# Graph-convolution token loop: frames cut as 64 and 11 nodes, four quarters' short ends mixed in shared 32-row tiles, layer-1 results in two PSUM banks by turns

**Profile.** One profiled execution on the slowest core, in us unless ns is written; L12 is line 12 of the kernel. 1 busy time (PEld: TensorE's weight loads), 2 busy tenths in 40 slices (PEclk: granted clock), 3 DMA queues, 4 the chain that ended last, 5 costly groups with the idle time before them and its releaser, 6 DMA issues. The chain is left out here.

```text
span 1548.8 us, 63953 instructions
## 1 busy us (share of the span) xinstructions
PE 1488.9 (96%) x22603; PEld 1157.1 (75%) x22603; DVE 1392.2 (90%) x3311; ACT 1224.3 (79%) x2912; POOL 1332.9 (86%) x1309
## 2 busy tenths in 40 slices
PE   7499999999999999999999999999895999999998
PEld 7477777777777777777777777777784888888887
DVE  6389999999999999999999999999878999999998
ACT  3388888888888888888888888888345777877776
POOL 2289999999999999999999999999677888888887
PEclk9999999999999999999999999999986999999999
DMA  5300000000000000000000000001020000000001
GB/s 118 101 9 8 8 7 7 7 8 8 8 8 7 7 8 8 8 8 7 7 8 8 8 8 7 7 7 26 9 54 22 0 0 0 0 0 0 0 0 41
DMA packets 21671, 21.68 MB, mean 14 GB/s; under 512 B 12254, under 2 KB 19342, under 8 KB 21271
## 3 DMA queue, kind: packets, MB, share of 16 engines
q1 hardware_dynamic: 19482, 19.28, 4.7%
q0 software_dynamic: 1120, 1.44, 0.4%
q10 hardware_dynamic: 1044, 0.64, 0.2%
HBM read 14.43 MB, written 6.92 MB: 14 GB/s over the span
## 5 line engine op out<-in xcount | busy, mean ns | idle before, releaser
L727 DVE SCALAR_TENSOR_TENSOR y<-ps,negb,abar 128x375 f32<-128x375 f32 x820 | 459.0, 601 | 20.9 <-PE ps L622 2.1
L600 PE MATMUL ps<-AThi,y0hi 64*128 64x150 f16 (+1 forms) x4920 | 446.0, 218 | 4.1 <-POOL y0lo L678 3.9
L600 PE MATMUL ps<-ATlo,y0hi 64*128 64x150 f16 (+1 forms) x4920 | 446.1, 214 | 0.0
L600 PE MATMUL ps<-AThi,y0lo 64*128 64x150 f16 (+1 forms) x4920 | 445.8, 215 | 0.0
L678 POOL TENSOR_TENSOR y0lo<-y_whole,y0hi 128x384 f16<-128x384 f32 x410 | 375.8, 917 | 43.1 <-issue 14.9
L692 POOL TENSOR_TENSOR y<-y 128x370 f32<-128x370 f32 x410 | 400.9, 978 | 0.9 <-DVE y L727 0.8
L1307 POOL TENSOR_TENSOR rs<-var,expo 128x8 f32<-128x8 f32 x180 | 313.5, 1753 | 54.1 <-DVE var L1374 54.1
L648 ACT ACTIVATE y0hi<-ps 128x384 f16<-128x384 f32 x410 | 217.8, 531 | 149.5 <-PE ps L582 145.0
L622 PE MATMUL ps<-z_whole,W1s 128*128 128x375 f32 x820 | 313.6, 504 | 0.0
L657 ACT ACTIVATE z_whole<-ps 128x375 f32<-128x375 f32 x615 | 293.2, 535 | 0.8 <-PE ps L600 0.7
L734 DVE TENSOR_REDUCE pooledT<-y 128x380 f32 (+1 forms) x410 | 223.1, 545 | 51.7 <-POOL y L692 51.4
(11 more groups left out here) (190 smaller groups left out, 2476.4 us busy)
## 6 DMA issues: line engine op xcount, KB each, us to landing
z_static<-z_rows SPq DMA_DIRECT2D x410, 18.0 KB
xs<-in_x_v SPq DMA_DIRECT2D x5, 720.7 KB, 9.5
z_rows<-zp SPq DMA_DIRECT2D x10, 240.0 KB
h_rows<-h SPq DMA_DIRECT2D x16, 96.0 KB, 1.8
h2r<-h_rows SPq DMA_DIRECT2D x6, 256.0 KB, 2.6
out<-h2r SPq DMA_DIRECT2D x6, 256.0 KB, 2.3
z_rows<-zp POOLq DMA_DIRECT2D x5, 240.0 KB, 3.0
h<-in_txt SPq DMA_DIRECT2D x1, 512.0 KB, 4.7
```

The source lines that it names most:

```text
L600: last = nc.tensor.matmul(ps[:, Z1B + 2 * p + j, f0 * V:f0 * V + w], y[rows, par, p, t * C:(t + 1) * C], a[rows, BAND0[t]:BAND0[t] + w], s ...
L727: nc.vector.scalar_tensor_tensor(y1[:, par, 2 * p + i].rearrange("p f v -> p (f v)"), ps[:, Y1B[p][i], 0:GV], negb1[:, 0:1], abar[:].rearr ...
```

**Old kernel.**

- time, median of 3 runs: 1547.32 us (1545.96 to 1547.57)
- span of the profiled execution: 1548.8 us
- busy share of the span: TensorE, VectorE, ScalarE, GpSimd: 96%, 90%, 79%, 86%
- granted TensorE clock from 100 to 1050 us: 1.00 of full speed
- costliest groups: `weigh` on VectorE, `halve` on GpSimd: 459.0 us, 400.9 us
- mix products on TensorE (three groups of 4920): 446.0, 446.1 and 445.8 us

**Reference program.**

```python
B, T, V = (64, 64, 75); DIMS = [3, 128, 128, 64]

def _layer(x, A, W, b, g, be, m, v, relu):
    x = jnp.einsum('btvc,co->btvo', x, W)
    x = jnp.einsum('uv,btvo->btuo', A, x)
    x = x + b
    x = (x - m) * (g * jax.lax.rsqrt(v + EPS)) + be
    if relu:
        x = jax.nn.relu(x)
    return x
x = _layer(x, A, W0, b0, g0, be0, m0, v0, relu=True)
x = _layer(x, A, W1, b1, g1, be1, m1, v1, relu=True)
x = _layer(x, A, W2, b2, g2, be2, m2, v2, relu=False)
return x.mean(axis=2)
...
h = _L0_tok_ref(...)
h = jnp.concatenate([h, txt], axis=1)
h = h + _L0_attn_ref(_layernorm(h, axis=-1), ...)
h = h + _L0_ffn_ref(_layernorm(h, axis=-1), ...)   # 30 rounds of layer norm and a 64x64 product
```

**Modification.** A frame is no longer cut where the chunks of 64 happen to fall. Its first 64 nodes form a main chunk that only touches that frame (75 columns); its last 11 nodes go with those of the other frames into 32-row tiles, one tile for each quarter: 11 rows of each of two frames and half of the middle frame, so two such tiles per quarter (225 columns each) hold all five frames. The four quarters' 32-row tiles use the four row groups of the array. The tiles are mixed first, both of them, and start the sum in PSUM; the main chunks add to it. `setup` stores its product in this order, and its padding is now zeroed in SBUF rather than PSUM.

The layer-1 results use banks 6 and 7 by turns: the two late quarters of the turn before, then the two split quarters of this turn. A split product therefore waits until `weigh` has read the late result from the same bank. `pool_nodes` becomes one sum over the two early quarters of a turn and the two late ones of the turn before, and stands ahead of the late `weigh`. ScalarE evicts two high parts and one whole value, then layer 0's second call, then the two late whole values.

```diff
-                def mix(it, par, p, last_one):
...
-                    for t in range(CHUNKS):
-                        f0, w = SPAN[t]
-                        for y, a in ((y0hi, AThi), (y0hi, ATlo), (y0lo, AThi)):
-                            for j in range(2):
-                                rows = slice(HALF * j, HALF * j + HALF)
-                                last = nc.tensor.matmul(ps[:, Z1B + 2 * p + j, f0 * V:f0 * V + w],
-                                                        y[rows, par, p, t * C:(t + 1) * C], a[rows, BAND0[t]:BAND0[t] + w],
...
+                    def main(p, f):
+                        call, t = divmod(f + 1, 3)
+                        for n, (y, a) in enumerate(parts(call, p * HC + t * C)):
+                            for i in range(2):
+                                rows = slice(HALF * i, HALF * i + HALF)
+                                last = nc.tensor.matmul(ps[:, Z1B + 2 * p + i, f * V:(f + 1) * V], y[rows], a[rows, 0:V],
+                                                        start=False, stop=(f == GF - 1 and n == 2), skip_group_check=True)
+                        return last
+
+                    def rest(half):
+                        c0 = V + half * RESTW
+                        for n, (y, a) in enumerate(parts(0, half * HC)):
+                            for q in range(QUART):
+                                rows = slice(TAIL * q, TAIL * q + TAIL)
+                                nc.tensor.matmul(ps[:, Z1B + q, REST_F0[half] * V:REST_F0[half] * V + RESTW], y[rows], a[rows, c0:c0 + RESTW],
+                                                 start=(half == 0 and n == 0), stop=False, skip_group_check=True, tile_position=(TAIL * q, 0))
+
+                    pe.wait_ge(y0lo_by_dve, it * 2 + 1)
+                    pe.wait_ge(y0lo_by_pool, it * 2 + 1)
+                    if late(it, 1):
+                        pe.wait_ge(z1f_done, it * 3)
+                    for half in range(2):
+                        rest(half)
+                    for p in range(2):
+                        for f in range(2):
+                            main(p, f)
+                    pe.wait_ge(y0lo_by_dve, it * 2 + 2)
+                    pe.wait_ge(y0lo_by_pool, it * 2 + 2)
+                    for p in range(2):
+                        for f in range(2, GF):
+                            last = main(p, f)
+                        last.then_inc(z1_ready, 1)
+
+                def layer1_split(it, u):
+
+                    pe.wait_ge(z1lo_done[u], it + 1)
+                    if late(it, 1):
+                        pe.wait_ge(y1_done[2 + u], it)
+                    o = ps[:, Y1B[u], 0:GV]
+                    nc.tensor.matmul(o, W1hi[:], z1hi[:, u, :], start=True, stop=False)
+                    nc.tensor.matmul(o, W1hi[:], z1lo[:, u, :], start=False, stop=False)
+                    nc.tensor.matmul(o, W1lo[:], z1hi[:, u, :], start=False, stop=True).then_inc(y1_ready[u], 1)
+
+                def layer1_late(it, par, i):
+
+                    pe.wait_ge(y1_done[i], it + 1)
+                    nc.tensor.matmul(ps[:, Y1B[2 + i], 0:GV], W1s[:], z1late[:, par, i, :],
+                                     start=True, stop=True).then_inc(y1_ready[2 + i], 1)
...
+                def body(it, par, pair):
+                    if more(it):
                         layer0(it + 1, 1 - par, 0, pair + 2)
...
+                    mix(it, par)
+                    if more(it):
                         layer0(it + 1, 1 - par, 1, pair + 2)
                     if late(it, 1):
...
+                        for i in range(2):
+                            layer1_late(it - 1, 1 - par, i)
+                    for u in range(2):
+                        layer1_split(it, u)
...
             @block.scalar
...
+                def body(it, par, pair):
+                    if more(it):
                         y0_high(it + 1, 1 - par, 0)
...
+                    act.wait_ge(z1_ready, it * 2 + 1)
+                    for u in range(2):
+                        nc.scalar.activation(z1hi[:, u, :], ps[:, Z1B + u, 0:GV], ACT.Identity).then_inc(z1hi_done, 1)
+                    z1_whole(z1f[:], 1)
+                    if more(it):
                         y0_high(it + 1, 1 - par, 1)
+                    act.wait_ge(z1_ready, it * 2 + 2)
+                    for i in range(2):
+                        z1_whole(z1late[:, par, i, :], 2 + i)
...
             @block.gpsimd
...
+                def body(it, par, pair):
+                    if more(it):
                         y0_low(it + 1, 1 - par, 0)
-                    z1_low(it, par)
                     if late(it, 1):
                         halve(it - 1, 1 - par, 0)
-                    if not last:
+                    z1_low(it)
+                    if more(it):
                         y0_low(it + 1, 1 - par, 1)
                     if late(it, 1):
-                        halve(it - 1, 1 - par, 1)
+                        halve(it, par, 1)
...
             @block.vector
...
+                def body(it, par, pair):
+                    if more(it):
+                        y0_low(it + 1, 1 - par, 0)
+                    z1_low(it)
                     if late(it, 2):
...
+                        pool_nodes(it - 2, par)
+                        dve.wait_ge(pooled, it - 1)
                     if late(it, 1):
...
+                        for u in range(2, QUART):
+                            weigh(it - 1, par, u)
+                    if more(it):
+                        y0_low(it + 1, 1 - par, 1)
...
+                    for u in range(2):
+                        weigh(it, par, u)
```

More of the change, by code:

```diff
@@ L55 @@
 FW = FR * D
[L59 to L66, removed]
-def band_pieces():
-    out = []
-    for t in range(CHUNKS):
[L73 to L78, removed]
+MAIN = HALF
+REST = V - MAIN
+TAIL = P // QUART
+ZMAIN = GF * P
+ZREST = QUART * HALF
+ZW = 2 * ZMAIN + ZREST
+ZHALF = ZMAIN + P
+RESTW = 3 * V
+REST_F0 = (0, GF - 3)
+BANDW = V + 2 * RESTW
+MID = GF // 2
+SHARE = (REST + 1) // 2
+def band_pieces():
+    out = [(MAIN * i, 0, 0, MAIN) for i in range(2)]
+    for half in range(2):
+        first = REST_F0[half]
+        rows = [(n * REST, f, MAIN, REST) for n, f in enumerate(f for f in range(first, first + 3) if f != MID)]
+        rows.append((2 * REST, MID, MAIN + half * SHARE, REST - SHARE if half else SHARE))
+        for r, f, v, n in rows:
+            out += [(TAIL * q + r, V + half * RESTW + (f - first) * V, v, n) for q in range(QUART)]
     return out
 def build(nc, x_v, txt, AT, A, W0T, W1, W2, par01, par1, par2, weights, out):
-    zs = nc.dram_tensor("z_rows", [GROUPS, 2, 2, CIN, PAIRS * HC], F16, kind="Internal").ap()
+    zs = nc.dram_tensor("z_rows", [GROUPS, 2, CIN, ZW], F16, kind="Internal").ap()
     h2_dram = nc.dram_tensor("h2_rows", [B * S, D], F32, kind="Internal").ap()
@@ L283, in z_whole @@
                     k, q = divmod(n, QUART)
-                    nc.scalar.activation(zf[0:ZP, k, :, q // 2, :, q % 2, :],
-                                         ps[0:ZP, n % BANKS, 0:GP].rearrange("p (h t e) -> p h t e", h=2, e=HALF),
-                                         ACT.Identity).then_inc(zf_done, 1)
+                    z = ps[0:ZP, n % BANKS, 0:GV].rearrange("p (f v) -> p f v", v=V)
+                    p, i = divmod(q, 2)
+                    m0 = p * (ZMAIN + ZREST)
+                    rest = zf[0:ZP, k, ZMAIN:ZMAIN + ZREST].rearrange("p (h q e) -> p h q e", h=2, q=QUART)[:, :, q, :]
+                    nc.scalar.activation(zf[0:ZP, k, m0:m0 + ZMAIN].rearrange("p (f i e) -> p f i e", f=GF, i=2)[:, :, i, :],
+                                         z[:, :, 0:MAIN], ACT.Identity)
+                    ends = ps[0:ZP, n % BANKS, 0:2 * RESTW].rearrange("p (h f v) -> p h f v", h=2, v=V)[:, :, 0:2, MAIN:V]
+                    nc.scalar.activation(rest[:, :, 0:2 * REST].rearrange("p h (f e) -> p h f e", f=2), ends, ACT.Identity)
+                    mid = ps[0:ZP, n % BANKS, MID * V + MAIN:MID * V + MAIN + 2 * SHARE]
+                    last = nc.scalar.activation(rest[:, :, 2 * REST:2 * REST + SHARE], mid.rearrange("p (h e) -> p h e", h=2), ACT.Identity)
+                    last.then_inc(zf_done, 1)
                 def roots():
@@ L296, in z_high @@
                     act.wait_ge(zf_done, (k + 1) * QUART)
+                    if k == 0:
+                        act.wait_ge(pad_clear, 1)
                     nc.scalar.activation(high(k), whole(k), ACT.Identity,
@@ L358, in x_max @@
                                      apply_absolute_value=True).then_inc(x_reduced, 1)
-                v_.memset(ps[:, 0:BANKS, GV:GP], 0.0).then_inc(pad_clear, 1)
+                for k in range(ZK):
+                    last = v_.memset(zf[:, k, ZMAIN:ZMAIN + ZREST].rearrange("p (q e) -> p q e", e=TAIL)[:, :, 2 * REST + SHARE:TAIL], 0.0)
+                last.then_inc(pad_clear, 1)
                 link(v_.memset(mx[:], 0.0))
@@ L506, in sem @@
```

(189 more changed lines are left out.)

98 lines of the change are left out of this document (25 added, 73 removed).

**Effect.** Slower: a run takes 11.3% more time than it did.

The changed kernel takes 1722.36 us (1718.96 to 1722.64) against 1547.32 us: 11.25% slower, 175 us, ratio 1.1125 with a 95% interval of 1.1105 to 1.1145.

A forecast was written before the change was run, and what follows sets the result against it. The prediction took a closed loop of waits across TensorE, ScalarE and VectorE as the bound: 5.4 us a turn against 4.94, times 205 turns, +95 us, with setup changing by a few us at most. Forecast 1642 us, range 1575 to 1690.

The forecast's parts named there:

- TensorE's work falls: Mixing in the token loop: 1.88 us a turn becomes 1.05 plus 0.56 us, said to be 0.3 to 0.4 us less.
- The saving is not on the path that sets the end: Token loop: a cross-engine loop sets the turn; TensorE would stand about 1 us before the first split product.
- The loop, its members and their order: First mixed banks, z1hi, z1lo, node sum, two late weighs, second split product, layer 0, mixing: 5.4 us a turn.
- The length of the loop: Token loop: the waits and work from first mixed banks round to the next sum to 5.4 us a turn, against 4.94.
- The rival: Token loop: shorter signals and earlier late weighs leave slack; engines' work, 4.65 us a turn, gives 1490 us; faster 0.17.

**Why the prediction had the direction right and the size wrong.**

**The cause.** The kernel is 175 us slower because the two split layer-1 products of a turn must now wait until VectorE has read the late results from the same two PSUM banks. That closes a loop of waits through TensorE, ScalarE and VectorE which is 5.81 us long, where a turn took 4.93 us. With nothing but this reuse of two banks put into the old kernel, it took 1737.5 us against 1548.5, although its order of work on VectorE was still the old one. The old kernel had four banks for these results, and TensorE had no idle time in the token loop.

**TensorE's work falls: right, by less than said.** The prediction said that mixing would shrink by 0.3 to 0.4 us a turn; its own terms (1.88 us against 1.05 + 0.56) give 0.27. Mixing went from 2.04 to 1.74 us, but with the gap that now stands ahead of the first tile the stretch from one call of layer 0 to the other shrank by 0.18 us on average. The sets of four 32-row tiles of 225 columns started 0.10 us apart, which is the 0.094 us of 225 columns at 2.4 GHz, so the four do run side by side. The Trainium skill, "TensorEngine Tiling (Array Packing)", Key Properties, says that tiles work independently of each other; these starts agree.

**The saving is not on the path that sets the end: right.** It became idle time: TensorE's busy share between 400 and 800 us fell from 100% to 85%, and it waited 165 us of the span for VectorE ahead of the split products, 0.8 us a turn where the prediction had said about 1 us. The Trainium skill, "TensorEngine Tiling (Array Packing)", PSUM Bottleneck, warns that tiling makes TensorE faster and not the reading of PSUM. Here no engine is full, so it is the order of reading and refilling two banks that hurts, not the amount.

**The loop, its members and their order: right.** The prediction named it from code and rows of before: first mixed banks, z1hi, z1lo, the doubled node sum, two late weighs, the second split product, layer 0, mixing. Two edits that leave all work as it is moved the time as members of a loop do: with the node sum ahead of z1lo the kernel took 1612.9 us instead of 1722.4, and with the first two quarters signalled 0.21 us sooner it took 1678.3 us (0.21 us x 205 = 43 us).

**The length of the loop, summed to 5.4 us a turn: the step that failed.** It is 5.81 us, and 0.4 us over 205 turns is the 80 us that were missing. The prediction's terms add up to 5.45, not 5.4, so 10 us of the 80 are a slip in the sum. The rest is in the terms. In the timeline of the changed kernel, where a shorter and a longer turn alternate when they are counted from the last matmul of the first banks to the next one:

| stretch | predicted us | measured us |
|---|---|---|
| last matmul of the first banks to z1hi's start | 0.3 | 0.23 |
| z1hi and its signal | 0.6 | 0.52 |
| z1lo | 0.46 | 0.47 |
| node sum of 760 elements, signal | 1.0 | 0.97 |
| two late weighs, signal to TensorE | 1.18 | 1.27 |
| second split product, and what follows until layer 0 starts | 0.48 | 0.57, 0.70 in every second turn |
| layer 0 until the first tile starts | 0.17 | 0.28, 0.38 in every second turn |
| first tile to the last matmul of the first banks | 1.26 | 1.40 |
| sum | 5.45 | 5.71 and 5.94, 5.82 on average |

The terms of ScalarE and VectorE were right to within 0.1 us, and their errors nearly cancel. TensorE's three stretches came out 0.34 us too short in one turn and 0.57 us in the next, because they were taken as columns over clock, end to end. Two kinds of gap were missing.

The first stands where the height of the row tiles changes: 0.09 us between the last split pass and layer 0 (407.26 and 0.16 us for its columns, to 407.51), 0.12 us between layer 0 and the first tile (407.51 + 0.16 to 407.79), 0.10 us between the last tile and the first main chunk (402.57 + 0.10 to 402.77). The last two came with the tiles. The gap before layer 0 is in the kernel before as well (404.50 + 0.16 to 404.75) and was part of its measured turn; in a turn built up from columns it was missing.

The second comes in every second turn, where the stretches before and after the first call of layer 0 are 0.13 and 0.10 us longer (401.32 to 401.70 to 402.08, against 407.26 to 407.51 to 407.79). That is 0.11 us a turn on average, some 24 us in all. The program's loop holds two turns, so this may be where TensorE goes back to the loop's start; no run tested it. The four other kernels with the banks by turns, in which TensorE stands waiting too, show the longer step before layer 0 (0.37 us or more where the other turn has 0.26); the kernel before has 0.25 to 0.26 us in every turn.

**The rival, that signals are shorter and the engines' own work of 4.65 us a turn sets the pace (1490 us): wrong.** The signal from VectorE to TensorE is 0.14 to 0.2 us (a weigh that starts at 405.67 and lasts 0.56 us, a product at 406.42), and even with the node sum out of the way a turn is 5.28 us (VectorE's 606 instructions in 400 us, eight a turn), because a bank can't be filled again before the late product is made (1.0 us), weighed (0.55) and signalled (0.2).

**Tiles and banks apart.** With the banks, the orders and the joint sum but the old 64-row chunks the kernel took 1664.2 us; the tiles add 58 us to that although they cut TensorE's work. They delay the first signal: the tiles of all four quarters come first and the main chunks of the quarters by turns, so the first two banks are ready 1.40 us after mixing starts, and z1hi starts 1.9 to 2.0 us after layer 0 does, against 1.6 us with the old chunks. How the tiles would do with the old four banks was not tried. All four banks of mixed values are opened by the first tiles, and two of them held layer-1 results in the old kernel, so the two halves of the change are not independent.

**What to carry to other kernels.**

Before a buffer or PSUM bank is shared between two uses within one turn, write out the closed loop it makes: who fills, who reads, what stands ahead of the reader on its in-order engine, back to the filler. If that loop is longer than the busiest engine's work a turn, it is the new pace, and savings on any engine are worth nothing outside it. Columns over clock came out too short for TensorE's part here, so add the gaps that a timeline shows between its groups (0.1 us each here), and look for the second loop behind the first before promising what a reorder gives back.

**What the runs showed of the hardware.**

TensorE shows a gap when the height of the row tiles changes. Between the last set of 32-row tiles, started at 402.57 and 0.10 us long by the step of its neighbours, and the first 64-row chunk at 402.77 lies 0.10 us, with no wait of the program between them. From the start of layer 0 to the start of mixing it takes 0.28 us where mixing begins with a 32-row tile (407.51 to 407.79) and 0.18 us where it begins with a 64-row chunk (404.75 to 404.93, kernel before). Between 64-row layer 0 (three steps of 128 columns, 0.16 us) and the 128-row f32 product it is again 0.10 us (403.82 to 404.08), in both kernels (402.07 to 402.33 before). From 64-row mixing to 64-row layer 0 the step is the usual 0.04 us (403.78 to 403.82). The Trainium skill, "TensorEngine Tiling (Array Packing)", Key Properties, states that changing the tiling mode, not just the tile, drains TensorE; these gaps agree with it. No run changed the height alone, so the size is read from timelines.

The 75-column pairs with a new weight load each held a step of 0.035 us over thirty pairs (402.77 to 403.82), close to the 0.031 us of their columns: the loads stayed hidden.
